# Gated cross-attention and experts in one kernel: the row maxima of the scores in two halves, with part of the query mask added by TensorE

## The edit

There are still eight pairs, now one in each step `g`. For the pairs 0 and 1, TensorE writes the query mask (as a high and a low part against the identity) into the banks ahead of the scores, and VectorE takes both maxima of a bank in one reduction; for the other six pairs VectorE adds the mask as before. The maxima go in two halves: after pair 3 the first, after pair 7 the second, each with a transposition in a fill of banks 6 and 7, a ScalarE copy and one transfer; the second half is transposed in step 1 of the next turn. The fills of the two banks are numbered by a list. The transposes of the stacks are plain matmuls in fp32r. The raw masks are put in columns of `CTXT` whose sequence is done with. VectorE does the rotary step one pair earlier, and the adapter keys after pair 6. GpSimd and ScalarE bound and split the query mask too.

```diff
-            MX = sc("row_max", [P, 4, 2, 2, QUADS // 2])
-            MXS = sc("max_split", [P, 4, 2, 2, QUADS])
-            MXT = sc("max_t", [P, TOK], F32R)
-            mask_q_sb = sc("mask_q", [P, 2, TOK])
-            mask_raw = sc("mask_raw", [P, 2, TOK])
+            MX = sc("row_max", [P, 2, 2, QUADS // 2, 4])
+            MXS = sc("max_split", [P, 2, 2, 2 * QUADS // 2 * 4])
+            MXT = sc("max_t", [P // 2, TOK], F32R)
+            mq_hi = sc("mask_q_hi", [P, 2, TOK], F32R)
+            mq_lo = sc("mask_q_lo", [P, 2, TOK], F32R)
...
-            FX, FQK, FV, FA, FQT0, FQT1, FKT0, FAT0, FKT1, FAT1 = range(10)
-            PAIRS = ((0,), (1,), (2,), (3,), (4, 5), (6, 7), (), ())
+            FX, FQK, FV, FA, FQT0, FQT1, FKT0, FAT0, FKT1, FAT1, FO0, FO1, FM0, FM1 = range(14)
+            MASKED_BY_VECTOR = (2, 3, 4, 5, 6, 7)
+            @classmethod
+            def fill_order(cls):
+                front = [cls.FX, cls.FQK, cls.FV, cls.FA, cls.FQT0, cls.FQT1, cls.FKT0, cls.FAT0]
+                order = [(f, 0) for f in front + [cls.FKT1, cls.FAT1]]
+                order += [(cls.FX, 1), (cls.FQK, 1), (cls.FV, 1), (cls.FM0, 0), (cls.FA, 1), (cls.FQT0, 1),
+                          (cls.FM1, 0), (cls.FQT1, 1), (cls.FKT0, 1), (cls.FAT0, 1)]
+                for b in range(NSEQ):
+                    if 0 < b + 1 < NSEQ:
+                        order += [(cls.FKT1, b + 1), (cls.FAT1, b + 1)]
+                    if b > 0:
+                        order += [(cls.FM1, b), (cls.FO0, b - 1), (cls.FO1, b - 1)]
+                    if b + 2 < NSEQ:
+                        order += [(f, b + 2) for f in front[:4]]
+                    if b + 1 < NSEQ:
+                        order += [(cls.FM0, b + 1)]
+                    if b + 2 < NSEQ:
+                        order += [(f, b + 2) for f in front[4:]]
+                return order + [(cls.FO0, NSEQ - 1), (cls.FO1, NSEQ - 1)]
...
+            def fill_ready(self, pe, f, b):
+                n = self.number[f, b]
+                if n > 1:
+                    pe.wait_ge(self.mread[n % 2], n // 2)
+                return ps[:, 6 + n % 2, :]
+            def filled(self, eng, f, b):
+                n = self.number[f, b]
+                eng.wait_ge(self.mdone, n + 1)
+                return ps[:, 6 + n % 2, :]
+            def used_up(self, eng, f, b):
+                n = self.number[f, b]
+                eng.wait_ge(self.mread[n % 2], n // 2 + 1)
+            def read(self, f, b):
+                return self.mread[self.number[f, b] % 2]
...
             def masks_sync(self, sp, b, par):
-                sp.dma_start(mask_q_sb[:, par, :], mask_q[b]).then_inc(self.mask_in[par], 16)
-                sp.dma_start(mask_raw[:, par, :], mask_k[b]).then_inc(self.mask_in[par], 16)
+                sp.wait_ge(self.cl, b + 1)
+                sp.dma_start(mq_raw[:, b, :], mask_q[b]).then_inc(self.mask_in[par], 16)
+                sp.dma_start(mask_raw[:, b, :], mask_k[b]).then_inc(self.mask_in[par], 16)
...
             def maxima_blocks_sync(self, sp, b, part):
-                sp.wait_ge(self.mxt_sb, b + 1)
-                for t in range(4):
-                    at = 32 * t + 16 * part
-                    sp.dma_start(QB[32 * t + 24:32 * t + 28, 4 * part:4 * part + 4, t, :].bitcast(F32),
-                                 MXT[at:at + 16, :].bitcast(F32)).then_inc(self.qb[part], 16)
+                self.used_up(sp, self.FM0 + part, b)
+                sp.dma_start(QB[24:28, 4 * part:4 * part + 4, :, :].bitcast(F32),
+                             MXT[:].bitcast(F32)).then_inc(self.qb[part], 16)
...
                 for part in range(2):
                     self.query_blocks_sync(sp, FIRST, 0, part)
+                for part in range(2):
                     self.maxima_blocks_sync(sp, FIRST, part)
                 def body(b, par, front, blocks):
-                    if front:
-                        sp.wait_ge(self.sqread, 2 + 16 * (b + 1))
-                        sp.wait_ge(self.mask_lo, b + 1)
-                        self.masks_sync(sp, b + 2, par)
                     for slot in range(2):
                         sp.wait_ge(later_lo, 1 + 2 * b + slot)
                         sp.dma_start(w_raw[:, self.next_weights(b, slot)], w_ffn1[2 * b + slot]
                                      ).then_inc(in_raw[slot], 16)
+                    if b > 0:
+                        self.maxima_blocks_sync(sp, b, 1)
                     if blocks:
-                        for part in range(2):
-                            self.query_blocks_sync(sp, b + 1, 1 - par, part)
-                            self.maxima_blocks_sync(sp, b + 1, part)
+                        self.query_blocks_sync(sp, b + 1, 1 - par, 0)
+                    if front:
+                        self.masks_sync(sp, b + 2, par)
+                    if blocks:
+                        self.maxima_blocks_sync(sp, b + 1, 0)
+                        self.query_blocks_sync(sp, b + 1, 1 - par, 1)
...
                     for q in range(4):
                         g = g0 + q
-                        mm = pe.transpose(bank[:, q * P:(q + 1) * P],
-                                          stack[:, 4 * g:4 * g + 4, :].rearrange("p h d -> p (h d)"), ident[:])
+                        mm = pe.matmul(bank[:, q * P:(q + 1) * P],
+                                       stack[:, 4 * g:4 * g + 4, :].rearrange("p h d -> p (h d)").bitcast(F32R),
+                                       ident_r[:], start=True, stop=True)
                     mm.then_inc(self.mdone, 1)
             def sq_tensor(self, pe, b, par, m):
                 if m == 0:
                     for f in (self.FKT0, self.FAT0):
-                        self.used_up(pe, self.half_front(b), f)
-                    if b is not FIRST:
-                        pe.wait_ge(self.mxt_sb, b)
+                        self.used_up(pe, f, b)
                 if m == 4:
                     for f in (self.FKT1, self.FAT1):
-                        self.used_up(pe, self.half_front(b), f)
+                        self.used_up(pe, f, b)
                 pe.wait_ge(self.sqread, 16 * b + 2 * m + 2)
+                if m == 0:
+                    pe.wait_ge(self.mask_lo, 2 * b + 2)
+                by_vector = m in self.MASKED_BY_VECTOR
+                for k in (2 * m, 2 * m + 1) if not by_vector else ():
+                    own = ps[:, k % 2, :].rearrange("p (j w s) -> p j w s", j=2, w=2)[:, :, 0, :]
+                    for n, part in enumerate((mq_hi, mq_lo)):
+                        pe.matmul(own, ident_r[:], part[:, par, :].unsqueeze(1).to_broadcast([P, 2, TOK]),
+                                  start=(n == 0), stop=False, skip_group_check=True)
                 for j in range(2):
                     for k in (2 * m, 2 * m + 1):
                         r, g0 = self.max_heads(k)
                         rows = slice(32 * r, 32 * r + 32)
                         mm = pe.matmul(ps[:, k % 2, 256 * j:256 * j + 256], QT[rows, par, g0 + j, :],
-                                       KAT[rows, par, g0 + j, :, :], start=True, stop=True)
+                                       KAT[rows, par, g0 + j, :, :], start=by_vector, stop=True,
+                                       skip_group_check=not by_vector)
                         if j == 1:
                             mm.then_inc(self.sq, 1)
-            def max_tensor(self, pe, b):
-                pe.wait_ge(self.maxed, b + 1)
-                pe.transpose(ps[:, 0, 0:P], MXS[:].rearrange("p t h w n -> p (t h w n)"), ident[:]
-                             ).then_inc(self.mxt, 1)
+            def max_tensor(self, pe, b, part):
+                pe.wait_ge(self.maxed, 2 * b + part + 1)
+                bank = self.fill_ready(pe, self.FM0 + part, b)
+                pe.transpose(bank[0:P // 2, 0:P], MXS[:, part].rearrange("p s n -> p (s n)"), ident[:]
+                             ).then_inc(self.mdone, 1)
             def sk_tensor(self, pe, b, par, g):
                 if g % 4 == 0:
-                    pe.wait_ge(self.qb[g // 4], 128 * (b + 1))
+                    pe.wait_ge(self.qb[g // 4], 80 * (b + 1))
                 if g == 0:
-                    pe.wait_ge(self.mask_lo, b + 1)
+                    pe.wait_ge(self.mask_lo, 2 * b + 1)
...
...
                             self.pv_tensor(pe, b, par, g - 1)
                         elif out:
                             self.pv_tensor(pe, b - 1, 1 - par, QUADS - 1)
-                        pairs = self.PAIRS[g] if maxima else ()
-                        for m in pairs[:1]:
-                            self.sq_tensor(pe, b + 1, 1 - par, m)
+                        if maxima:
+                            self.sq_tensor(pe, b + 1, 1 - par, g)
                         if g in (0, 1) and late:
                             self.turn_tensor(pe, b + 1, [self.FAT1 if g else self.FKT1])
+                        if g == 1 and out:
+                            self.max_tensor(pe, b, 1)
```

(150 more changed lines are left out.)

77 lines of the change are left out of this document (26 added, 51 removed).

## The program it belongs to

```python
def _layernorm(x, axis=-1, eps=1e-05):
    m = jnp.mean(x, axis=axis, keepdims=True)
    v = jnp.var(x, axis=axis, keepdims=True)
    return (x - m) / jnp.sqrt(v + eps)

def _L1_xattn_ref(hidden_states, attention_mask, adapter, Wq, Wk, Wv, Wo, gate):
    # 32 heads of 8 channels; _rotate_half and the cos/sin tables are the usual rotary ones
    ...
    q = split_heads(hidden_states @ Wq, q_len)
    k = split_heads(hidden_states @ Wk, q_len)
    v = split_heads(hidden_states @ Wv, q_len)
    q = q * cos + _rotate_half(q) * sin
    k = k * cos + _rotate_half(k) * sin
    scores = jnp.einsum('bhqd,bhkd->bhqk', q, k) * inv_sqrt_d
    scores = scores + attention_mask
    scores = jnp.maximum(scores, jnp.finfo(scores.dtype).min)
    w = jax.nn.softmax(scores.astype(jnp.float32), axis=-1).astype(q.dtype)
    attn_output = jnp.einsum('bhqk,bhkd->bhqd', w, v)
    a_k = split_heads(adapter @ Wk, adapter_len)
    a_v = split_heads(adapter @ Wv, adapter_len)
    a_scores = jnp.einsum('bhqd,bhkd->bhqk', q, a_k) * inv_sqrt_d
    a_scores = jnp.tanh(gate) * jax.nn.softmax(a_scores.astype(jnp.float32), axis=-1).astype(q.dtype)
    attn_output = attn_output + jnp.einsum('bhqk,bhkd->bhqd', a_scores, a_v)
    attn_output = attn_output.transpose(0, 2, 1, 3).reshape(bsz, q_len, hid)
    return attn_output @ Wo

x = x + jnp.tanh(g_xattn[0]) * _L0_xattn_ref(_layernorm(x), ...)
x = x + jnp.tanh(g_ffn[0]) * _L0_ffn_ref(_layernorm(x), ...)
x = x + jnp.tanh(g_xattn[1]) * _L1_xattn_ref(_layernorm(x), mask_Bx1xSxS_fk0, ctx_2048, ...)
x = x + jnp.tanh(g_ffn[1]) * _L1_ffn_ref(_layernorm(x), ...)
```

## Where the time went without the edit

| | |
|---|---|
| median of 3 runs | 762.27 us (759.84 to 762.65) |
| the profiled execution: its own time, its span | 762.52 us, 760.7 us |
| TensorE busy | 662.8 us (87%) |
| VectorE busy | 441.1 us (58%) |
| ScalarE busy | 312.2 us (41%) |
| GpSimd busy | 187.5 us (25%) |
| mean granted TensorE clock | 0.924 of full |
| chain that ended last | 64% TensorE, 24% VectorE, 3% DMA |

### One profiled run, no edit

The page is one execution under the profiler, slowest core; times in us unless marked ns, Lnnn a source line. Parts: engine busy times, 40 slices in busy tenths (PEclk is TensorE's granted clock), DMA queues, the critical chain, the costliest instruction groups (busy, mean ns, idle before and its releaser), DMA issues.

```text
span 760.7 us, 13924 instructions
## 1 busy us (share of the span) xinstructions
PE 662.8 (87%) x5384; PEld 532.6 (70%) x5384; DVE 441.1 (58%) x1427; ACT 312.2 (41%) x599; POOL 187.5 (25%) x224
## 2 busy tenths in 40 slices
PE   2766599999999856898999898899694999999998
PEld 1222399999999744566666666666463888888887
DVE  7999845555555435366576767656334454555453
ACT  2112044444444331465536364554252344444442
POOL 7565420000000032041413233231020222222212
PEclk9999689999999975699999999998696999999999
DMA  5343100000000000112021111112020000000000
GB/s 179 115 140 118 65 21 1 1 1 1 1 1 1 14 12 0 43 36 69 19 64 24 54 45 34 44 36 64 7 58 1 1 8 8 8 8 8 8 8 8
DMA packets 20833, 25.36 MB, mean 33 GB/s; under 512 B 2720, under 2 KB 16416, under 8 KB 20512
## 3 DMA queue, kind: packets, MB, share of 16 engines
q1 hardware_dynamic: 20768, 24.47, 11.1%
HBM read 19.75 MB, written 1.05 MB: 27 GB/s over the span
## 4 chain that ended last, share of the span: by engine, by line
PE 64%; DVE 24%; DMA 3%; ACT 2%; SPq 2%; issue 2%; POOL 1%; DVEq 0%; ACTq 0%; PEldq 0%
PE ps L83 16%; PE ps L85 15%; PE ps L84 15%; PE ps L1079 4%; PE ps L651 4%; PE ps L1060 3%; DVE ps L1340 3%; PE ps L1041 3%; DVE xn_then_rope L1360 3%; DVE w_lo L227 3%; DVE row_max L1337 3%; DVE mixed_t L377 2%; PE ps L1063 2%; DVE z L369 2%; SPq L916 2%; DMA q_blocks<-max_t 2%
## 5 line engine op out<-in xcount | busy, mean ns | idle before, releaser
L83 PE MATMUL ps<-w_hi,xt_hi 128*128 128x352 f32 (+4 forms) x368 | 133.6, 363 | 2.2 <-DVE xt_lo L484 1.9
L84 PE MATMUL ps<-w_lo,xt_hi 128*128 128x352 f32 (+4 forms) x368 | 127.9, 348 | 0.0
L85 PE MATMUL ps<-w_hi,xt_lo 128*128 128x352 f32 (+4 forms) x368 | 127.7, 347 | 0.0
L610 ACT ACTIVATE silu_gate<-ps 128x176 f32<-128x176 f32 (+1 forms) x168 | 56.6, 338 | 140.8 <-PE ps L85 140.5
L1337 DVE TENSOR_REDUCE row_max<-ps 128x2 f32<-128x256 f32 x128 | 53.4, 417 | 94.6 <-PE ps L1041 94.6
L1262 ACT ACTIVATE probs<-ps 128x1024 f32<-128x1024 f32 x64 | 65.6, 1024 | 59.5 <-PE ps L1063 59.4
L83 PE MATMUL ps<-w_hi,hidden_t_hi 128*128 128x256 f32 (+1 forms) x272 | 81.9, 301 | 0.0
L83 PEld LDWEIGHTS ps<-w_hi,xt_hi 128*128 128x128 f32 x368 | 71.5, 194 | 9.7 <-DVE xt_lo L484 2.7
L84 PE MATMUL ps<-w_lo,hidden_t_hi 128*128 128x256 f32 (+1 forms) x272 | 76.2, 280 | 0.0
L85 PE MATMUL ps<-w_hi,hidden_t_lo 128*128 128x256 f32 (+1 forms) x272 | 76.2, 280 | 0.0
L85 PEld LDWEIGHTS ps<-w_hi,xt_lo 128*128 128x128 f32 x368 | 71.5, 194 | 6.0
(11 more groups left out here) (170 smaller groups left out, 1377.6 us busy)
## 6 DMA issues: line engine op xcount, KB each, us to landing
w_raw<-in_w_ffn SPq DMA_DIRECT2D x32, 404.0 KB, 3.3
q_blocks<-q_t SPq DMA_DIRECT2D x64, 48.0 KB
toeplitz<-in_toep SPq DMA_DIRECT2D x16, 128.0 KB, 2.1
residual<-in_x SPq DMA_DIRECT2D x2, 512.0 KB, 4.6
ctx_t<-in_ctx_t SPq DMA_DIRECT2D x1, 1024.0 KB, 7.3
wa_raw<-in_w_attn SPq DMA_DIRECT2D x1, 1024.0 KB, 4.9
q_blocks<-max_t SPq DMA_DIRECT2D x64, 8.0 KB
out<-residual SPq DMA_DIRECT2D x8, 128.0 KB, 1.7
```

The costliest lines, as they stand in the source:

```text
L83: pe.matmul(out, hi, w_hi, start=first, stop=False)
L84: pe.matmul(out, hi, w_lo, start=False, stop=False)
L85: return pe.matmul(out, lo, w_hi, start=False, stop=last)
L610: act.activation(self.silu_of(u), self.parts(u)[0], ACT.Silu).then_inc(self.silu, 1)
```

## Measured

Run time went up by 6.7%.

The changed kernel takes 813.03 us (median of 4 runs, 809.74 to 815.7) against 761.68 us before (here from four runs; the table above has three of them): 1.0675 times as long, with a 95% interval of 1.0623 to 1.0727. That is 51 us slower, where 746 us was forecast. The profiled execution took 814.97 us, its span 813.1 us.

The account below looks back on a forecast made before the run. TensorE was taken as the attention's fullest engine, delayed by its own waits and lowered clock; -2.4 us per sequence, -17 us over seven, and about -1 us ahead gave 744, rounded to 746 us, 8 in 10 between 734 and 758.

Parts of the forecast that it names:

- The term of -0.8 us a turn: Attention, next sequence's first scores: maxima in halves put 0.8 us of transfer wait behind other work.
- The strongest counter-case: Chain of bank fills: two more fills in fixed order, one more 2 us TensorE wait per sequence; 765 us, slower 0.06.
- its own sum: Attention, per sequence: -1.2 - 0.8 - 1.0 - 0.4 + 1.0 = -2.4 us; over seven sequences -17 us.
- 1.0 us a turn as regained: Clock behind TensorE's first wait: of 1.7 us clock loss, 1.0 us counted as gain.
- 0.4 us a turn for spreading the pairs: Attention: double pairs are spread and VectorE has room (22.8 of 34.2 us), worth perhaps 0.4 us.
- not 1.1: VectorE, TensorE-masked pair: one 512-wide reduction per score bank, 1.1 us against 1.6 us when vector-masked.
- the 1.2 us of gain counted: Fourth score pair's wait for VectorE's third-pair maxima: 1.2 of the 1.8 us taken as removed.
- the transposes as plain matmuls change nothing: Transposes done as plain matmuls: counted as no change.

## Looking back

### Why the prediction was wrong

**The main cause.** The changed kernel is 51 us slower because TensorE waits in new places, and the largest of them, 27.5 of the 51 us, is that the second half of the maxima is issued too late. Its transfer stands in SyncE's program behind a weight load that waits for GpSimd to free the place. The maxima lay ready at 399.8 us, the transfer was issued at 407.4 and landed at 411.2, and TensorE stood still for 3.1 to 3.5 us in each steady turn (the 44 us in which one sequence goes through), 27 us in seven turns. With that one transfer moved ahead of the weight load, and nothing else, no such wait was left and the time fell from 813.0 to 785.5 us, still 3.4% above the kernel before. The second cause is that VectorE makes the low part of the adapter keys late: made one pair earlier, and nothing else changed, the kernel took 793.8 us. With both edits it took 757.9 us, level with the kernel before (0.9962 of its time), so undoing these two is enough to undo the slowdown. The third is the late low part of the query mask: with all three undone the kernel took 741.3 us.

**The step that failed.** The prediction took off 0.8 us a turn for the wait for the transfer: in halves it would lie behind other work, "because the second half is needed only four steps later". The distance on TensorE is right: VectorE finishes that half at the end of one turn, and TensorE uses it in step 4 of the next. What was left out is the engine that issues the transfer. In the diff the call stands behind both weight loads, and the second load of a turn waits for a split that follows step 3 of ScalarE. The slack was spent before SyncE came to the transfer. The term of -0.8 us a turn was in truth +2.4 us (3.2 instead of 0.8), before the clock. Two more waits were put at nothing, the late keys at 2.2 us and the late mask at 1.7 us a turn.

**The strongest counter-case was priced too low.** The prediction named the chain of bank fills as what could end on the other side, with one more wait of 2 us a turn and 765 us, and gave 0.06 to any outcome slower by over 0.5%. By the terms of its own sum that wait makes -2.4 into -0.4 us a turn, which is about 758 us and not yet slower; 765 us needs most of the gains to fail as well. One such wait is there, 2.2 us, and moving the keys one pair earlier removed it and 19 us. With the first maxima put in between, the first query transposes come to stand in the bank of the adapter projection, which is free only when VectorE has made the low part of the keys; the change puts that behind pair 6, and TensorE makes pair 6 just before those transposes. But it was one of three waits. The late mask, too, was not considered: GpSimd makes its low part behind a norm that waits for the end of VectorE's turn (variance done at 433.2 us, mask at 434.6, wait of 1.7 us).

**The clock was counted on the wrong side.** The prediction took 1.0 us a turn as regained, because a wait would become shorter. In the changed kernel TensorE stood still for 9.1 us in a steady turn (1.0, 1.0, 3.2, 2.2 and 1.7) instead of 3.3, and the granted clock of the turn fell from 0.95 to 0.85. What that cost can be read from the same matmuls at full clock: with the three waits removed, a turn at a clock of 1.00 kept TensorE busy for 30.1 us, and in the changed kernel the same matmuls took 35.2 us. So the clock cost 5.1 us in a turn. Before, TensorE was busy for 30.9 us; without the 1.0 us of added mask matmuls the turn at full clock would have 29.1, so the clock cost about 1.8 us (an estimate). The 10.1 us by which a turn grew are then 5.8 us of waits, 3.3 us of clock and 1.0 us of mask matmuls. The Trainium skill ("TensorE: Matmul & The Clock Gate", section "HAM oscillation — how this bites in real kernels") describes this shape: a DMA wait in every block lets the clock fall, so that the next block starts at the lower rate. The trace agrees: 0.58 in the 4.8 us behind the transfer's wait. A fall also follows a wait that is not for a DMA: 0.50 in 5 us shortly behind the 1.7 us for the query mask.

**The clock couples the causes.** Removing the transfer's wait alone took away 29.6 us of standing still in the attention (from 300 us to the output projection of the last sequence) and nothing of TensorE's work (262.3 to 262.6 us, clock 0.84 to 0.85), so the clock came back not at all while the other waits stood. Making the mask early gave 2.7 us by the medians while the two other waits stood (9.9 us between the profiled executions, so its worth there is uncertain), and 16.6 us once they were gone (757.9 to 741.3 us), about half of it as shorter work at a higher clock. Alone the three edits gave 49.4 us, together 71.7 us. So a sum of terms, each priced by itself, is wrong here. Why the same wait is followed by a fall of the clock in one turn and not in the next stays open.

**What came near, and by luck.** The kernel with the three waits removed takes 741.3 us, near the 746 us forecast, but not for the reasons given. The forecast was 2.4 us off each of seven turns; the three steady turns read changed by 0.8 us more to 1.9 us less. The seventh turn gave 12.9 us (38.1 to 25.2 us, clock 0.73 to 1.00). Before, this turn had no projections of a later sequence to fill the time between the two pairs of a step, and TensorE waited 1.8 us for VectorE three times, two of them inside the double pairs. A mean clock of 0.73 means the lower level for 0.27 / 0.5, over half of the turn. The forecast had 0.4 us a turn for spreading the pairs.

**Mis-sized terms.** A pair masked by TensorE takes VectorE 1.28 us (two reductions of 512 elements, 0.64 us apart), not 1.1, so it saves 0.3 us against 1.6, not 0.5. The wait at the third pair fell from 1.8 to 1.0 us, less than the 1.2 us of gain counted. With VectorE masking all pairs, on top of the three edits, that wait was 1.6 us and the kernel took 743.9 us, against 741.3 with TensorE's share: ratios of 0.9779 (0.9752 to 0.9806) and 0.9743 (0.9719 to 0.9768) to the kernel before. So this part decides little either way. That the transposes as plain matmuls change nothing was not tried alone. Which of the even spread of the pairs, the halves and the earlier rotary step brings how much of the gain also stays open.

### What to carry to other kernels

When a dependency gets more slack on the engines that compute, follow it through the engine that issues its transfer: everything ahead of that issue in its program, and what each of those waits for, is part of the path. A transfer that is needed soon belongs ahead of a bulk load that may wait. And where the clock follows the waits, don't judge an edit by its gain alone while other waits stand: remove them together, and then take one back.

### What the runs showed of the hardware

- The clock makes a wait cost more or less than its length. Removing the 13.1 us of waiting for the adapter keys gave 19 us. Removing 3.2 us of waiting for the transfer in each turn left a turn of 43.9 us at a clock of 0.79, where the turn with the wait had 0.85 and 44.2 us. Its next turn, with the same work but without the 1.7 us of waiting for the mask, had 0.88 and 38.3 us.
- With all three waits removed (the transfer's, the keys' and the mask's), two waits of 1.0 us, 3 us apart, are left in each steady turn. In one turn they were followed by a fall of the clock (0.95 over the turn, 33.8 us), in the next one, with the same two waits, not (1.00, 32.2 us); the turn after took 34.9 us at 0.90.
- The issue record of the maxima's DMA does not show when it lands: the record is 0.59 us long, and the matmul that needs the data starts 3.8 us after its start. The Trainium skill ("Perfetto Trace Analysis", section "Per-instruction lifecycle: what the profiler-reported window actually captures") says that the data movement of a DMA falls outside of the window that its slice shows. The trace agrees with this.
